# Cross-attention on eight cores: the first sample's inverse root applied to its query products, vectors loaded with the key weights, fillers of 64 columns, factors on GpSimd, last value products a step apart

## The chip, the cores and the metric

One Trainium2 chip, all eight NeuronCores. The batch of 64 samples is split, eight samples to a core, and the cores don't talk to each other. The metric is the device time in microseconds of the slowest core. A core has TensorE (matmuls, with the loading of weights shown as a queue of its own), VectorE (DVE), ScalarE (ACT), GpSimd (POOL), and SyncE (SP), which here only issues transfers.

## The reference

A sample x is 64 channels by 256 positions, its context likewise. Everything is float32.

```python
mu = jnp.mean(input, axis=(1, 2), keepdims=True)
var = jnp.var(input, axis=(1, 2), keepdims=True)
xn = (input - mu) * jax.lax.rsqrt(var + EPS)
xn = xn * gamma[None, :, None] + beta[None, :, None]
q = jnp.einsum('oc,ncs->nos', Wq, xn) + bq[None, :, None]
kv = jnp.einsum('od,nds->nos', Wkv, context) + bkv[None, :, None]
# 8 heads of 64 channels, scale = 64 ** -0.25 on q and on k
att = jax.nn.softmax(jnp.einsum('nhqc,nhkc->nhqk', q * scale, k * scale), axis=-1)
y = jnp.einsum('nhqk,nhkc->nhqc', att, v)
out = jnp.einsum('co,nos->ncs', Wo, y) + bo[None, :, None]
return input + out
```

The mean and the variance of a sample are taken over all its channels and positions.

## The kernel before

**What it multiplies.** The weights of queries and keys are multiplied with each other first (`qk`), and those of values and output too (`u`), so the keys themselves are never formed: the scores are (qk-transformed normalised x, called `t`) times the context, and the values are the context times `u`. The first is a "query product", the second a "value product". The query bias, the key weights and beta give a column `d_col` that is added where the query products are copied out of PSUM.

**Steps.** A core handles 32 steps: 8 samples by 4 blocks (`BLOCKS`) of query rows. A step is: scores in PSUM (TensorE, line 419), their negative row maxima (DVE, 681), exponentials with row sums (ACT, 508), reciprocals (DVE, 687), the division (POOL, 812), a transpose of the probabilities (DVE, 699), and the mixing of values into the output accumulator (TensorE, 442). In turn i of the loop TensorE does the scores of step i + 2, then fillers in turns 0 to 3, value products and query products of later samples, and a quarter of the mixing of the sample before. Score banks and probability slots are reused, so the scores of step k wait for the exponentials of step k - 2.

**Order.** Every engine's order is written out by hand, and engines wait on semaphores. `VALUE_STEPS` says in which turn each value product is issued. It uses the two "shared" PSUM banks, which query products use as well; `SHARED_ORDER` gives the order, and each user waits until the one before has been copied out. The value product of a sample from 1 on is copied by ACT (562), written to DRAM by SP (258) and read back turned, in four transfers (262). SP's queue holds these and the output stores (252) in one order. The last sample's two value products are both in turn 25.

**The head.** SP loads the first two samples' own share for the moments (`x_res_first`), x and the context of sample 0, waits for the weights of queries and keys (two transfers issued by ACT, 574 and 575), and loads the rest. ACT's third transfer is the small `vectors` (gamma, beta and biases), its fourth `wvo`. DVE takes channel moments (604, 609), TensorE sums the means over the channels with a matrix of ones (344), DVE centres, squares and adds (614, 617, 620), TensorE sums again (349), DVE adds EPS (625), POOL takes the power -0.5 (785), DVE multiplies by gamma and the score scale (`factor`, 630) and normalises sample 0 in two parts (639). TensorE then projects the queries of sample 0 (359), and ACT and DVE copy them out (528, 669), the first part for block 0 alone. The same statistics for samples 2 to 7 run during steps 0 to 3; there DVE normalises sample 2 (648), POOL the others (794, 802).

**Fillers.** `keep_busy` issues matmuls of a 128x128 matrix of ones with itself, whose results nobody reads, ahead of the mean's sum (7), the variance's sum (2), the weights' products (3) and the beta biases (1), and in turns 0 to 3 of the loop (3, 3, 3, 1). A float32 matmul is two weight loads and two matmul instructions in the trace.

**TensorE's order in the head** (lines 448 to 464): fillers, mean's sum, fillers, variance's sum, fillers, `query_key_products` (294), `key_biases` (304), filler, `beta_biases` (314), the two parts of the first queries (359), scores of step 0, `output_value_products` (325), scores of step 1, the query products of sample 1 (380).

Of the kernel before, what the change touches and what calls it, by code (L numbers as in the profile page):

```python
# [25 lines left out]
ALU = mybir.AluOpType  # L26
# [22 lines left out]
FIRST_NORMALISED = PAIR + 1  # L49

# [3 lines left out]
KEEP_BUSY = {"mean": 7, "variance": 2, "weights": 3, "qk": 1}  # L54

STEP_FILLERS = {0: 3, 1: 3, 2: 3, 3: 1}
# [12 lines left out]
VALUE_STEPS = [0, 1, 2, 3] + [4 * s - 3 + 2 * o for s in range(2, B - 1) for o in range(2)] + [4 * B - 7, 4 * B - 7]  # L69
# [28 lines left out]
def build(nc, x_res_first, x_first, ctx_first, x_second, x_res_rest, x_rest, ctx_rest, wq, wk, wvo, vectors, out):  # L98
    scratch = nc.dram_tensor("scratch", (B, P, 2, HP, 2 * C), F32, kind="Internal").ap()
    stack = ExitStack()  # L100
    with stack:
# [14 lines left out]
        wk_sb = sb("wk_sb", [P, HP, CK])  # L116
        wvo_sb = sb("wvo_sb", [P, 2, HP, C])
        vec = sb("vec", [P, VECTORS])
# [16 lines left out]
        spread = sb("spread", [P, B])  # L135
# [3 lines left out]
        minus_half = sb("minus_half", [P, B])  # L139
        xhat = sb("xhat", [P, B, S])  # L140
# [38 lines left out]
        mean_sums, var_sums, bias_sum = sums[:, 0:B], sums[:, B:2 * B], sums[:, 2 * B:2 * B + 1]  # L179
# [3 lines left out]
        ctx_first_loaded, ctx_rest_loaded = sem("ctx_first_loaded"), sem("ctx_rest_loaded")  # L183
        x_res_first_loaded, x_res_rest_loaded = sem("x_res_first_loaded"), sem("x_res_rest_loaded")
        vec_loaded = sem("vec_loaded")
        wqk_loaded, wvo_loaded = sem("wqk_loaded"), sem("wvo_loaded")
# [4 lines left out]
        centred_ready, square_ready, spread_ready = sem("centred_ready"), sem("square_ready"), sem("spread_ready")  # L191
        var_summed, variance_ready, rstd_ready = sem("var_summed"), sem("variance_ready"), sem("rstd_ready")
        mean_ready, factor_ready = sem("mean_ready"), sem("factor_ready")
        xhat_first_ready, xhat_second_ready = sem("xhat_first_ready"), sem("xhat_second_ready")
        xhat_third_ready, xhat_rest_ready = sem("xhat_third_ready"), sem("xhat_rest_ready")
# [18 lines left out]
        def wait_query_copied(eng, n):  # L214

            eng.wait_ge(t_copied, n - 1)

# [28 lines left out]
        def _(sync):  # L246
# [22 lines left out]
            sync.wait_ge(wqk_loaded, 2 * 16)  # L269
            sync.dma_start(x_sb[:, 1:2, :], x_second).then_inc(x_second_loaded, 16)  # L270
            sync.dma_start(x_res_sb[:, rest, :], x_res_rest).then_inc(x_res_rest_loaded, 16)
            sync.dma_start(x_sb[:, rest, :], x_rest).then_inc(x_rest_loaded, 16)
            sync.dma_start(ctx_sb[:, 1:, :], ctx_rest).then_inc(ctx_rest_loaded, 16)
# [610 lines left out]
```

## Time and profile before

| | us |
|---|---|
| median of 3 runs | 109.73 (109.59 to 110.04) |
| profiled execution, time | 110.11 |
| profiled execution, span of the slowest core (3) | 108.2 |
| shortest span (core 1) | 103.5 |

| engine, core 3 | busy us | share |
|---|---|---|
| TensorE matmuls | 99.3 | 92% |
| DVE | 88.1 | 81% |
| ACT | 83.8 | 77% |
| POOL | 71.6 | 66% |

The profile is one execution, taken on the slowest core; the span runs from its first to its last instruction. Busy shares are averages over a head of some 18 us, four steps in which the statistics of the other samples are made, some 20 steps in steady order, and a tail. Matmuls are pipelined and their ends are modelled, so two neighbours' durations overlap; the distance between starts tells the rate. In the chain of waits each piece is what released the next one, followed back from the end.

### The profile page before, as it was taken

How to read it: one execution, taken by the hardware profiler on the slowest of the kernel's cores; microseconds unless marked ns; L12 is line 12 of the kernel's file. 1: busy time of each engine (PE TensorE's matmuls, PEld its weight loads, DVE VectorE, ACT ScalarE, POOL GpSimd, SP SyncE). 2: the span in 40 equal slices, each digit the busy share in tenths (PEclk: the TensorE clock that was granted, in tenths of full speed). 3: DMA queues.
4: the chain of work that ended last, by engine and by line, in shares of the span. 5: the costliest groups of instructions: out<-in, count | busy, mean ns of one | idle time of the engine just before them, and what ended most of it. 6: DMA issues, size and time to landing. Idle time of an engine off the chain costs nothing.

```text
span 108.2 us, 2981 instructions; the slowest of 8 cores (103.5 to 108.2 us)
## 1 busy us (share of the span) xinstructions
PE 99.3 (92%) x1118; PEld 77.6 (72%) x1118; DVE 88.1 (81%) x142; ACT 83.8 (77%) x316; POOL 71.6 (66%) x53
## 2 busy tenths in 40 slices
PE   6899999989947999999999999999999959979990
PEld 6799966757724777777777777777777737658980
DVE  0232464999999999999999999999999992999941
ACT  0401229986749999999999999999999978688930
POOL 1024000584996769979997999799797775677810
PEclk9999999999999999999999999999999999999999
DMA  2959950000044400443145432604161525453010
GB/s 43 232 120 220 330 226 0 0 0 0 14 192 125 69 0 6 194 84 109 48 176 117 110 127 80 179 27 192 41 142 43 200 79 139 197 103 97 0 53 26
DMA packets 11373, 11.20 MB, mean 103 GB/s; under 512 B 992, under 2 KB 9952, under 8 KB 11360
## 3 DMA queue, kind: packets, MB, share of 16 engines
q1 hardware_dynamic: 10784, 10.49, 33.0%
q10 hardware_dynamic: 576, 0.53, 1.8%
q8 instruction: 9, 0.15, 0.6%
q14 instruction: 4, 0.03, 0.1%
HBM read 6.82 MB, written 4.19 MB: 102 GB/s over the span
## 4 chain that ended last, share of the span: by engine, by line
PE 65%; DVE 25%; DMA 3%; POOL 2%; issue 2%; DVEq 0%
PE score_banks L419 25%; PE acc_banks L442 23%; DVE neg_max L681 9%; DVE turned L699 7%; PE shared_banks L403 5%; PE shared_banks L380 4%; PE shared_banks L286 3%; DMA x_res_sb<-x_res_first 3%; POOL probs L818 2%; DVE factor L630 2%; DVE moments L604 2%; PE acc_banks L359 1%; DVE turned L709 1%; DVE v L725 1%; PE shared_banks L325 1%
## 5 line engine op out<-in xcount | busy, mean ns | idle before, releaser
L812 POOL TENSOR_TENSOR probs<-probs,recip 128x1024 f32<-128x1024 f32 x30 | 56.8, 1893 | 22.8 <-DVE recip L687 22.5
L508 ACT ACTIVATE probs<-score_banks,neg_max 128x256 f32<-128x256 f32 x128 | 59.9, 506 | 2.9 <-DVE neg_max L681 2.7
L681 DVE TENSOR_REDUCE neg_max<-score_banks 128x4 f32<-128x1024 f32 x32 | 38.8, 1214 | 5.5 <-PE score_banks L419 4.3
L419 PE MATMUL score_banks<-ctx_sb,t 64*128 64x256 f32 x256 | 37.4, 412 | 0.5 <-ACT probs L508 0.5
L699 DVE STREAM_TRANSPOSE turned<-probs 128x1024 f32<-128x1024 f32 x30 | 36.5, 1218 | 0.4
L442 PE MATMUL acc_banks<-turned,v 128*64 128x128 f32 (+1 forms) x576 | 34.1, 266 | 1.1 <-DVE turned L699 0.9
L442 PEld LDWEIGHTS acc_banks<-turned,v 128*64 128x64 f32 x576 | 27.8, 137 | 10.0 <-DVE turned L699 8.3
L508 ACT ACTIVATION_READ_ACCUMULATOR probs<-score_banks,neg_max 128x1 f32 x128 | 30.4, 238 | 0.0
L419 PEld LDWEIGHTS score_banks<-ctx_sb,t 64*128 64x128 f32 x256 | 23.5, 194 | 7.2 <-issue 5.4
L539 ACT ACTIVATE t<-shared_banks,d_col 128x256 f32<-128x256 f32 x26 | 11.3, 511 | 1.6 <-PE shared_banks L380 1.6
L562 ACT COPY v_keys<-shared_banks 128x512 f32<-128x512 f32 x14 | 9.0, 646 | 2.1 <-PE shared_banks L403 2.1
L403 PE MATMUL shared_banks<-u,ctx_sb 64*128 64x256 f32 x56 | 8.7, 387 | 1.2 <-issue 1.2
L380 PE MATMUL shared_banks<-xhat,qk 64*128 64x256 f32 x52 | 8.0, 383 | 1.6 <-DVE xhat L648 1.4
L286 PE MATMUL shared_banks<-ones 128*128 128x128 f32 x32 | 7.9, 416 | 1.0 <-POOL ones L780 1.0
L286 PEld LDWEIGHTS shared_banks<-ones 128*128 128x128 f32 x32 | 6.7, 304 | 1.3 <-POOL ones L780 1.0
L380 PEld LDWEIGHTS shared_banks<-xhat,qk 64*128 64x128 f32 x52 | 4.9, 187 | 2.9 <-DVE xhat L648 1.8
L403 PEld LDWEIGHTS shared_banks<-u,ctx_sb 64*128 64x128 f32 x56 | 5.2, 186 | 2.2 <-issue 1.5
L794 POOL TENSOR_SCALAR xhat<-x_sb,mean,factor 128x256 f32<-128x256 f32 x5 | 6.3, 1269 | 0.2 <-DVE factor L630 0.2
L785 POOL TENSOR_TENSOR rstd<-variance,minus_half 128x2 f32<-128x2 f32 (+1 forms) x2 | 2.1, 1037 | 6.0 <-DVE variance L625 6.0
L687 DVE RECIPROCAL recip<-denom 128x4 f32<-128x4 f32 x31 | 5.1, 163 | 0.0
L604 DVE BATCH_NORM_STATS2 moments<-x_res_sb 128x6 f32<-128x128 f32 x8 | 1.7, 282 | 4.0 <-DMA x_res_sb<-x_res_first 4.0
L518 ACT COPY qk<-score_banks 128x256 f32<-128x256 f32 x1 | 0.4, 373 | 4.9 <-PE score_banks L294 4.9
(62 smaller groups left out, 51.7 us busy)
## 6 DMA issues: line engine op xcount, KB each, us to landing
scratch<-v_keys SPq DMA_DIRECT2D x7, 512.0 KB, 2.8
v<-scratch SPq DMA_DIRECT2D x28, 128.0 KB, 3.3
ctx_sb<-ctx_rest SPq DMA_DIRECT2D x1, 896.0 KB, 9.8
x_sb<-x_rest SPq DMA_DIRECT2D x1, 768.0 KB, 7.6
out<-y SPq DMA_DIRECT2D x8, 64.0 KB, 1.6
x_res_sb<-x_res_rest SPq DMA_DIRECT2D x1, 384.0 KB, 5.8
wvo_sb<-wvo ACTq DMA_DIRECT2D x1, 256.0 KB, 4.7
wk_sb<-wk ACTq DMA_DIRECT2D x1, 128.0 KB, 3.3
```

What stands on the lines that cost most here:

```text
L286: pe.matmul(bank[:, 0:P], ones[:, :], ones[:, :], start=True, stop=True)
L380: mm = pe.matmul(banks[o], qk[r:r + C, j, :, :], xhat[r:r + C, s, :], start=True, stop=True)
L403: mm = pe.matmul(banks[h], stationary, moving, start=True, stop=True)
L419: mm = pe.matmul(score_banks[k % SCORE_SLOTS][:, o, K * half:K * half + K], t[r:r + C, s, BLOCKS * half + j, :, :], ctx_sb[r:r + C, s, :], ...
L442: mm = pe.matmul(acc[s % 2][C * half:C * half + C, QB * steps.start:QB * steps.stop], v[:, s, kb, o, :], turned[:, s % 2, o, kb, half, ste ...
L508: ins = act.activation(probs[:, k % PROB_SLOTS, o, half, :], score_banks[k % SCORE_SLOTS][:, o, K * half:K * half + K], ACT.Exp, bias=neg_ ...
L539: ins = act.activation(t[:, s, :, hp, :], banks[o].rearrange("r (b q) -> r b q", q=QB), ACT.Identity, bias=d_col[:, hp % 2, hp // 2:hp // ...
L562: act.copy(v_keys[:, s % 2, :, :, o, :], shared_banks[:, :, 0:HP * C].rearrange("r t (p c) -> r t p c", c=C)).then_inc(v_copied, 1)
L681: dve.tensor_reduce(neg_max[:, k, :], score_banks[k % SCORE_SLOTS][:, :, :].rearrange("r o (t k) -> r (o t) k", t=2), AX.X, ALU.max, negat ...
L699: dve.transpose(turned[:, s % 2, :, :, :, j, :].rearrange("r o b h q -> r o h b q"), probs[:, k % PROB_SLOTS, :, :, :].rearrange("r o h (b ...
L794: pool.tensor_scalar(xhat[:, s, :], x_sb[:, s, :], mean[:, s:s + 1], factor[:, s:s + 1], ALU.subtract, ALU.mult).then_inc(xhat_rest_ready, 1)
L812: pool.tensor_tensor(rows, rows, recip[:, k, :].unsqueeze(2).broadcast_to([P, 4, K]), ALU.mult).then_inc(probs_ready, 1)
```

## The change

- Sample 0 is centred and multiplied by gamma only (`centre_first`); its inverse root, which now holds the score scale too (the variance is multiplied by 64 after EPS), is applied as the scale of the copies of its query products on ACT and DVE. These wait for `rstd_ready`.
- The key biases and the query and key products come ahead of the variance's sum on TensorE. That sum is two accumulating matmuls, one of the channel variances and one of the squares; the addition on DVE (`spread`) goes. The square multiplies one centred copy in SBUF with a second in PSUM.
- `factor` moves from DVE to POOL, and sample 2 is normalised on POOL. POOL takes the second inverse root and the factors behind divide 1 instead of divide 2, and sample 2 behind divide 2.
- The vectors travel in the transfer of the key weights. The context of sample 1 has its own transfer.
- Fillers have 64 moving columns: 17 ahead of the mean's sum, 2 ahead of the beta biases, 6, 6, 6 and 2 in turns 0 to 3.
- The moments of samples 5 to 7 come behind the first reciprocal. The last sample's second value product is in turn 26.

```diff
-KEEP_BUSY = {"mean": 7, "variance": 2, "weights": 3, "qk": 1}
-STEP_FILLERS = {0: 3, 1: 3, 2: 3, 3: 1}
+KEEP_BUSY = {"mean": 17, "biases": 2}
+STEP_FILLERS = {0: 6, 1: 6, 2: 6, 3: 2}
-VALUE_STEPS = [...] + [4 * B - 7, 4 * B - 7]
+VALUE_STEPS = [...] + [4 * B - 7, 4 * B - 6]
...
             def keep_busy(n, bank=busy_bank):
                 for _ in range(n):
-                    pe.matmul(bank[:, 0:P], ones[:, :], ones[:, :], start=True, stop=True)
+                    pe.matmul(bank[:, 0:C], ones[:, :], ones[:, 0:C], start=True, stop=True)
...
             def sum_spreads(n, samples):
-                pe.wait_ge(spread_ready, n + 1)
-                pe.matmul(var_sums[:, samples], ones[:, :], spread[:, samples],
-                          start=True, stop=True).then_inc(var_summed, 1)
+                pe.wait_ge(square_ready, n + 1)
+                pe.matmul(var_sums[:, samples], ones[:, :], mean_var[:, samples, 1], start=True, stop=False)
+                pe.matmul(var_sums[:, samples], ones[:, :], square[:, samples], start=False, stop=True).then_inc(var_summed, 1)
...
             keep_busy(KEEP_BUSY["mean"])
             sum_means(first)
-            keep_busy(KEEP_BUSY["variance"])
-            sum_spreads(*NORMS[0])
-            keep_busy(KEEP_BUSY["weights"])
             query_key_products()
             key_biases()
-            keep_busy(KEEP_BUSY["qk"])
+            sum_spreads(*NORMS[0])
+            keep_busy(KEEP_BUSY["biases"])
             beta_biases()
...
# ScalarE, copy of the first queries (DVE likewise)
+                act.wait_ge(rstd_ready, 1)
-                                         ACT.Identity, bias=d_col[:, 0, j:j + 1])
+                                         ACT.Identity, bias=d_col[:, 0, j:j + 1], scale=rstd[:, 0:1])
...
-            act.dma_start(wk_sb[:, :, :], wk).then_inc(wqk_loaded, 16)
-            act.dma_start(wq_sb[:, :, :], wq).then_inc(wqk_loaded, 16)
-            act.dma_start(vec[:, :], vectors).then_inc(vec_loaded, 16)
+            act.dma_start(wk_vec_sb[:, :], wk_vectors).then_inc(wk_vec_loaded, 16)
+            act.dma_start(wq_sb[:, :, :], wq).then_inc(wq_loaded, 16)
...
# DVE
                 dve.tensor_tensor(centred[:, samples], mean_var[:, samples, 0], sums, ALU.subtract).then_inc(centred_ready, 1)
+                dve.tensor_tensor(centred_sums[:, samples], mean_var[:, samples, 0], sums, ALU.subtract
+                                  ).then_inc(centred_ready, 1)
...
-                dve.tensor_tensor(square[:, samples], centred[:, samples], centred[:, samples], ALU.mult
+                dve.tensor_tensor(square[:, samples], centred[:, samples], centred_sums[:, samples], ALU.mult
...
-                dve.tensor_scalar(variance[:, samples], var_sums[:, samples], EPS, None,
-                                  ALU.add).then_inc(variance_ready, 1)
+                dve.tensor_scalar(variance[:, samples], var_sums[:, samples], EPS, float(C),
+                                  ALU.add, ALU.mult).then_inc(variance_ready, 1)
...
# GpSimd
+            def join_factor(n, samples):
+                pool.wait_ge(wk_vec_loaded, 16)
+                pool.wait_ge(rstd_ready, n + 1)
+                pool.tensor_tensor(factor[:, samples], rstd[:, samples],
+                                   vec[:, GAMMA:GAMMA + 1].broadcast_to([P, samples.stop - samples.start]), ALU.mult
+                                   ).then_inc(factor_ready, 1)
...
             inverse_root(*NORMS[0])
-            normalise_second()
+            join_factor(*NORMS[0])
+            normalise(1)
             for k in range(STEPS - 2):
                 divide(k)
+                if k == 1:
+                    inverse_root(*NORMS[1])
+                    join_factor(*NORMS[1])
                 if k == 2:
-                    inverse_root(*NORMS[1])
+                    normalise(2)
```

## Rows read from the trace of the kernel before

**Rows 1.** Spans of the cores: span, and mean granted clock.
```profile
core 1: 103.5 us, clock 0.998
core 3: 108.2 us, clock 1.000
```
**Rows 2.** Timeline of core 3, head: start us, us, engine, line, operation, xcount, [idle before].
```profile
0.98 3.36 PE L286 MATMUL shared_banks<-ones 128*128 128x128 f32 x14 [0.98 <-POOL ones L780]
...
4.77 0.59 PE L344 MATMUL acc_banks<-mean_var,ones 128*128 128x2 f32 x2 [0.43 <-DVE mean_var L609]
...
6.00 0.55 PEld L349 LDWEIGHTS acc_banks<-spread,ones 128*128 128x128 f32 x2
...
6.43 1.40 PEld L286 LDWEIGHTS shared_banks<-ones 128*128 128x128 f32 x6
...
6.98 0.73 POOL L785 TENSOR_TENSOR rstd<-variance,minus_half 128x2 f32<-128x2 f32 x1 [6.02 <-DVE variance L625]
...
8.05 0.52 PEld L294 LDWEIGHTS score_banks<-wk_sb,wq_sb 64*64 64x64 f32 x16 [0.23 <-issue]
...
8.44 0.99 PEld L304 LDWEIGHTS score_banks<-vec,wk_sb 64*64 64x64 f32 x16
...
10.17 0.60 PE L314 MATMUL score_banks<-vec,qk 64*64 64x1 f32 x16
...
11.87 0.52 ACT L528 ACTIVATE t<-shared_banks,d_col 128x64 f32<-128x64 f32 x2 [2.67 <-PE shared_banks L359]
...
13.00 1.92 PE L419 MATMUL score_banks<-ctx_sb,t 64*128 64x256 f32 x8
```
**Rows 3.** Timeline of core 1, head.
```profile
4.78 0.53 PEld L286 LDWEIGHTS shared_banks<-ones 128*128 128x128 f32 x4
...
9.61 1.13 PE L419 MATMUL score_banks<-ctx_sb,t 64*128 64x256 f32 x8
```
**Rows 4.** Timeline of core 3, steps 0 to 3.
```profile
18.61 1.13 PE L419 MATMUL score_banks<-ctx_sb,t 64*128 64x256 f32 x8 [0.19 <-ACT probs L508]
...
22.34 1.89 POOL L812 TENSOR_TENSOR probs<-probs,recip 128x1024 f32<-128x1024 f32 x1 [0.29 <-DVE recip L687]
...
22.47 0.91 PE L286 MATMUL acc_banks<-ones 128*128 128x128 f32 x6
...
23.31 0.13 DVE L614 TENSOR_TENSOR centred<-mean_var,acc_banks 128x6 f32<-128x6 f32 x1
...
23.48 0.78 DVE L617 TENSOR_TENSOR square<-centred 128x6 f32<-128x6 f32 x1
...
26.75 0.89 PE L336 MATMUL acc_banks<-vec,wvo_sb 128*64 128x1 f32 x16
...
28.99 1.89 POOL L812 TENSOR_TENSOR probs<-probs,recip 128x1024 f32<-128x1024 f32 x1
...
29.18 1.72 DVE L630 SCALAR_TENSOR_TENSOR factor<-rstd,vec 128x6 f32<-128x6 f32 x1
```
**Rows 5.** Chain of waits, core 3: start us, us, what.
```profile
34.59 1.09 PE acc_banks L442 x16
...
86.08 1.06 PE score_banks L419 x8
87.15 0.43 PE shared_banks L403 x4
87.58 1.16 issue
...
91.58 1.23 DVE neg_max L681
```
**Rows 6.** The reads of `v` from 90 us on (first and last issue), and TensorE's forms, 98 to 103 us.
```profile
L262 SPq DMA_DIRECT2D v<-scratch x4: 568/598/602, 94.2 to 96.1; - x4
...
DMA to landing us min/median/max: 2.8/3.3/3.4
...
L442 PE MATMUL acc_banks<-turned,v 128*64 128x128 f32 x48 | 2.8, 275 | 0.0
```

More of the change, by code:

```diff
@@ L298, in key_biases @@
             def key_biases():
-                pe.wait_ge(vec_loaded, 16)
+                pe.wait_ge(wk_vec_loaded, 16)
                 for hp in range(HP):
@@ L602, in channel_moments @@
             def channel_moments(samples):
-                for s in range(samples.start, samples.stop):
+                for s in samples:
                     dve.bn_stats(moments[:, s, :], x_res_sb[:, s, :]).then_inc(moments_ready, 1)
@@ L635, in normalise_first, with centre_first @@
+            def centre_first(part):
                 dve.wait_ge(x_first_loaded, 16)
+                dve.wait_ge(wk_vec_loaded, 16)
                 dve.wait_ge(mean_ready, 1)
-                dve.wait_ge(factor_ready, 1)
-                for queries in (slice(0, QB), slice(QB, QH)):
-                    dve.tensor_scalar(xhat[:, 0, :].rearrange("r (h q) -> r h q", h=2)[:, :, queries],
-                                      x_sb[:, 0, :].rearrange("r (h q) -> r h q", h=2)[:, :, queries],
-                                      mean[:, 0:1], factor[:, 0:1], ALU.subtract, ALU.mult).then_inc(xhat_first_ready, 1)
@@ L643, in normalise_third @@
-            def normalise_third():
-                s = 2
-                dve.wait_ge(x_rest_loaded, 16)
-                dve.wait_ge(mean_ready, 2)
-                dve.wait_ge(factor_ready, 2)
-                dve.scalar_tensor_tensor(out=xhat[:, s, :], in0=x_sb[:, s, :], scalar=mean[:, s:s + 1],
-                                         in1=factor[:, s:s + 1].broadcast_to([P, S]), op0=ALU.subtract, op1=ALU.mult
-                                         ).then_inc(xhat_third_ready, 1)
+                queries = slice(0, QB) if part == 0 else slice(QB, QH)
@@ L652, in query_bias @@
+                dve.tensor_scalar(xhat[:, 0, :].rearrange("r (h q) -> r h q", h=2)[:, :, queries],
+                                  x_sb[:, 0, :].rearrange("r (h q) -> r h q", h=2)[:, :, queries],
+                                  mean[:, 0:1], vec[:, GAMMA:GAMMA + 1], ALU.subtract, ALU.mult).then_inc(xhat_first_ready, 1)
             def query_bias():
@@ L734, in _ @@
             dve.wait_ge(x_res_first_loaded, 16)
-            channel_moments(first)
+            channel_moments(range(PAIR))
             join_moments(first)
             channel_spread(*NORMS[0])
+            centre_first(0)
             sample_variance(*NORMS[0])
-            dve.wait_ge(vec_loaded, 16)
-            join_factor(*NORMS[0])
-            normalise_first()
+            centre_first(1)
             query_bias()
@@ L751, in _ @@
                 if i == 0:
+                    channel_moments(range(PAIR + 3, B))
                     join_moments(rest)
@@ L860 @@
         "wq": wq,
-        "wk": wk,
+        "wk_vectors": np.concatenate([wk.reshape(P, HP * CK), columns(gamma, beta, bo, L0_xattn_bq, bkv[H * C:])], axis=1),
         "wvo": np.stack([wv, wo], axis=1),
-        "vectors": columns(gamma, beta, bo, L0_xattn_bq, bkv[H * C:]),
     }
```

100 lines of the change are left out of this document (44 added, 56 removed).

## Prediction

> **What bounds the kernel now.** I read the spans of the cores first, because the time is that of the slowest: core 3 ends at 108.2 us, core 1 at 103.5 [rows 1]. The profiled execution took 110.11 us, 1.91 more than its span and 0.38 more than the median of the runs; I make the sum against 110.11 and take 0.38 off at its end.
>
> The timeline of the head shows where the cores part. On core 3 the first scores start at 13.00 us and their eight matmuls take 1.92; on core 1 they start at 9.61 and take 1.13 [rows 2, 3]. The column of the granted clock says 1.00 for both, so I read the clock off the instructions: a 128-column weight load of the fillers takes 0.213 us on core 3 (six in 1.40 us whose last lasts 0.33, so (1.40 - 0.33)/5) and 0.113 on core 1 (four in 0.53, last 0.19) [rows 2, 3]. That is 1.2 GHz against 2.4 GHz.
>
> From the timeline of steps 0 to 3 I take who is late there. From the first scores of step 0 (18.61) to the first mixing (34.59) pass 15.98 us for four steps [rows 4, 5], and DVE is the busy engine: three of its small operations take far longer than their size asks. `square` lasts 0.78 us for 6 columns and ends at 24.26, and the divide on GpSimd that began at 22.34 ends at 24.23; `factor` lasts 1.72 and ends at 30.90, the divide beside it at 30.88. `centred`, the same kind of operation with one operand in PSUM, takes 0.13 in the middle of a divide [rows 4]. So a DVE operation with both operands in SBUF waits here for GpSimd's to end.
>
> From 34.59 the chain of waits is TensorE alone: scores 1.06, a value or query product 0.43, a mixing of 1.02, 2.51 us a step, until a gap of 1.16 at 87.58; then from 91.58 it is DVE [rows 5]. The gap is the second value product of the last sample, put into the same step as the first, waiting for ScalarE to copy the first out of the shared bank.
>
> **The change, part by part.**
>
> *Fillers ahead of the mean.* 7 fillers of 128 columns become 17 of 64. The edit halves the moving operand; the stationary one stays 128x128. What sets the rate is in three rows. Two matmuls with 2 moving columns and 128 stationary ones (line 349) take (6.43 - 6.00)/2 = 0.215 us each between loads, as long as those with 128 moving columns (0.213). Sixteen loads of 64 stationary columns for a single moving one (line 304) take (0.99 - 0.22)/15 = 0.051 each, two at a time on the two halves of the rows, so 0.10 a pair [rows 2]. The time of a short matmul thus goes with its stationary columns, and a 64-column filler costs what a 128-column one does. Each is two instructions. The first 14 matmuls begin between 0.98 and 3.92 (0.98 + 3.36 - 0.42); 20 more at 0.213 make 4.3, and the loads of the mean's sum come at 8.19, behind 34 loads, if the slow level lasts. In the kernel before they began at 4.77. By bounds: if 64 columns cost half, 34 x 0.107 = 3.63, ending at 4.61 (a rival below); I take 0.213, since the row with 2 columns lies beyond 64 on the far side.
>
> *Does the clock rise during them?* No row shows 64-column fillers. On core 3 TensorE goes on at the low level through everything from 4.77, with no idle time longer than 0.23, until past 13.0, though mostly in matmuls with few columns [rows 2]; on core 1 it is high at 4.78, after unbroken 128-column fillers [rows 3]. The 64-column fillers lie between these. I take the low level, as on core 3; the other end is a rival.
>
> *The order behind them.* Query and key products and key biases go ahead of the variance's sum: 8.19 + 2 x 0.213 = 8.62, and they take (8.44 + 0.99) - 8.05 = 1.38, to 10.00. The sum of the variance is now two matmuls, four loads, 0.85: 10.85. Two fillers, 0.85: 11.70. From the beta biases to the copy of the first part pass 11.87 - 10.17 = 1.70: 13.40, against 11.87. The head is later by 1.5 us [rows 2]. Removed with it: DVE's `spread`, `factor` and the wait for the inverse root ahead of the normalising, all of which would have ended earlier. The root is now needed by the copy alone: from the variance's loads to its end pass 6.98 + 0.73 - 6.00 = 1.71, plus 0.43 for the two loads ahead, so 10.00 + 0.43 + 1.71 = 12.14, 1.3 ahead of the copies [rows 2]. If that cover went, each us beyond it would cost one. The copies' scaling, one more DVE subtraction into PSUM (0.13) and the joined transfer of vectors and key weights hide behind the 7.2 us of fillers; so do the transfers that SP issues behind `wait_ge(wq_loaded)`, which come no later than now. Bounds for the head: 1.2 to 1.9.
>
> *Steps 0 to 3.* DVE loses the wait of `square` (0.78 to 0.13), `spread` (0.13, as `centred`), `factor` (1.72) and gains one subtraction (0.13), 2.4 us in all, and it loses the normalising of the third sample on top. GpSimd takes `factor` and this `xhat`, in divides' gaps. TensorE's fillers there go from 10 to 20. Its own work from 18.61 to the first mixing is then: five scores 5.30; 20 fillers x 2 x 0.112 = 4.48, with 0.19 of latency at each of four blocks (the row of six instructions has 0.91, of which 6 x 0.112 is the rate and some overlaps what follows) 0.76; mean and variance 0.66; output biases 0.82 (0.89 less the overlap); four value and two query products 2.58 [rows 4, 5]. Sum 14.6, and 0.1 for a turn of DVE: 14.7, against 15.98. DVE's share would allow 2.4 and more; TensorE comes last now, and the gain is 1.3. Bounds: 2.0 if the added fillers fall into gaps, 0.6 if GpSimd's two small operations (0.73 us is the root's row, 0.13 DVE's nearest) both push a divide that DVE waits for.
>
> *Last values a step apart.* Without the gap the scores of step 28 start at 86.08 + 2.51 = 88.59 plus the moved product; by 2.51, 2.51 and 2.08 a step DVE's maxima can begin at 89.7 and are then paced by DVE (2.33) from the second on, where now they begin at 91.58: 1.7 at the last maximum [rows 5]. The moved product is followed by its copy, the write to DRAM and four reads; the last is issued at 96.1 and lands 3.3 later, 99.4, and is needed at 98.48 + 2.7 = 101.2 now, 99.5 then [rows 5, 6]. That issue stands behind an output store rather than behind the copy, so it moves little. Bounds 0.9 to 1.75; I take 1.7.
>
> Sum: 110.11 + 1.5 - 1.3 - 1.7 = 108.6; less 0.38 gives 108.3 in rounded terms. With the ends of all three parts the forecast's own range is 107.4 to 109.8.
>
> **A rule weighed.** The Trainium skill, "TensorE: Matmul & The Clock Gate" (Part 1), holds that the array's slow clock is the default and that sustained TensorE activity releases it. By that rule 17 fillers in a row would bring every core to the high level before the mean's sum. Core 3's unbroken but short-columned stretch speaks against it. Nothing in the sum rests on this.
>
> **The rivals.**
>
> 1. *The 64-column fillers do raise the clock on every core* by the time they end at about 8.0 (the rule above gives this). Behind them, all at 0.113: 8.0 + 0.22, products and biases 0.8, variance 0.45, fillers 0.45, and from beta biases to first scores 1.7, as on core 1: 11.6, which is 2.0 behind core 1. Core 1's span, 103.5, is 4.7 below core 3's [rows 1, 3]. 110.11 - 4.7 + 2.0 - 1.3 - 1.7 - 0.38 = 104.0. For it: uninterrupted fillers on core 1. Against it: core 3.
>
> 2. *A 64-column filler costs half.* They end at 4.61 and the mean is summed at 4.77 as now. Products to 6.58, variance 7.43, fillers 7.86, copies 9.56: 2.3 earlier; steps 0 to 3 gain 1.9. 110.11 - 2.3 - 1.9 - 1.7 - 0.38 = 103.8. Against it stand the 2-column rows.
>
> 3. *Slower: the slow clock lasts into step 0 and 1.* After the new fillers TensorE's level rises a stretch later than it does now on core 3, where the scores of 18.61 take 1.13 again [rows 4]. One step of TensorE (scores 1.06, six fillers 1.53, value 0.43) would take twice as long, 3.0 us more, and TensorE is what bounds these steps after the change. 108.3 + 3.0 = 111.3. It decides from 1.4 us of such work on (108.3 against 109.73). For it: the short matmuls from 4.77 on brought no rise on core 3. Against it: what follows them, from the first queries to the second scores, is the same sequence as now, and that is where core 3 rose.
>
> **How the numbers follow.** Forecast 0.62, rival 1 0.15, rival 2 0.10, rival 3 0.13. The likeliest is 108.3. With its own range 107.4 to 109.8 it holds too little for 8 in 10; taking in rivals 1 and 2 gives 103.7 to 109.9, which leaves out rival 3 and the forecast's edge. A measurement of this kernel can tell about 0.5% from no change, so faster means below 109.18 and slower above 110.28. Of the forecast's 0.62 about 0.49 lie below, 0.11 within, 0.02 above; with the rivals: faster 0.74, same 0.12, slower 0.14.
>
> **What the profile after would show.** Right: loads of the mean's sum near 8.2 on every core, weight loads of line 286 still 0.33 long at the low level, first copies near 13.4; no DVE operation over 0.3 us between the maxima of steps 1 and 3; first mixing at about 34.8; no gap between the last value products; spans of the cores within 1.5 us of each other. Rival 1 shows loads of 0.19 in the later fillers, rival 2 matmuls 0.107 apart, rival 3 loads of 0.33 beyond step 0. Wrong in the tail: TensorE waiting for `v` of sample 7 ahead of its first mixing.

## The result and the profile after

The changed kernel takes 113.19 us (median of 4 runs, 113.01 to 113.37) against 109.87 (109.59 to 110.04) for the kernel before beside it, 1.030 times as long. A fifth run took 111.43; it is the only one of the five in which no core's clock came out at 0.985 or below. Taken over 111.43, 113.01 and 113.08 the ratio is 1.024, with an interval of 1.013 to 1.035. So the kernel is slower, where faster was forecast; whether by more than 2% is open. Both 113.19 and 111.43 lie outside the range of 103.7 to 109.9. The profiled execution took 113.08. In three groups of the runs below (e1 to e4, e9 to e12, e18) other causes held one or more pairs of cores at a lower clock, whatever the kernel; of those I compare spans of undisturbed cores, and a time is some 1.8 us over the longest span.

Spans of the cores, to be held against [rows 1]:

```profile
core 0: 109.8 us, clock 1.000
core 4: 111.3 us, clock 0.985
core 7: 109.1 us, clock 1.000
```

Before, spans lay between 103.5 and 108.2; now they are 109.1 to 111.3, and 109.1 is slower than the slowest of before. Five cores of eight (1 to 4 and 6) show a clock of 0.984 or 0.985, the others 1.000. In the other runs it was four cores, two, one, and in the run of 111.43 none.

The timeline of the slowest core's head (start us, us, engine, line, operation, xcount, [idle before]) answers to [rows 2]:

```profile
0.98 7.33 PEld L300 LDWEIGHTS shared_banks<-ones 128*128 128x128 f32 x34 [0.98 <-POOL ones L769]
...
8.19 0.55 PEld L359 LDWEIGHTS acc_banks<-mean_var,ones 128*128 128x128 f32 x2
...
8.75 0.52 PEld L309 LDWEIGHTS score_banks<-wk_vec_sb,wq_sb 64*64 64x64 f32 x16
...
10.14 0.50 PEld L365 LDWEIGHTS acc_banks<-mean_var,ones 128*128 128x128 f32 x2
...
11.02 1.09 PE L300 MATMUL shared_banks<-ones 128*128 128x64 f32 x4
...
11.51 0.77 POOL L774 TENSOR_TENSOR rstd<-variance,minus_half 128x2 f32<-128x2 f32 x1 [10.54 <-DVE variance L631]
12.04 0.52 PEld L329 LDWEIGHTS score_banks<-wk_vec_sb,qk 64*64 64x64 f32 x16
...
13.74 0.70 ACT L534 ACTIVATE t<-shared_banks,d_col,rstd 128x64 f32<-128x64 f32 x2 [3.84 <-PE shared_banks L375]
...
14.87 1.92 PE L426 MATMUL score_banks<-ctx_sb,t 64*128 64x256 f32 x8
```

34 loads in 7.33 us, the last of them 0.33 long, are (7.33 - 0.33) / 33 = 0.212 us each: the narrow filler costs what the wide one did, and the level is 1.2 GHz to the end, as 0.213 was on [rows 2]. On no core do these loads get shorter. The first scores come at 14.87, 1.87 later than at 13.00.

Steps 0 to 3, same view, against [rows 4]:

```profile
20.48 1.14 PE L426 MATMUL score_banks<-ctx_sb,t 64*128 64x256 f32 x8 [0.65 <-ACT probs L513]
...
25.85 0.16 DVE L625 TENSOR_TENSOR square<-centred,acc_banks 128x6 f32<-128x6 f32 x1
...
29.25 0.20 POOL L780 TENSOR_TENSOR factor<-rstd,wk_vec_sb 128x6 f32<-128x6 f32 x1
```

`square` takes 0.16 where it took 0.78, in the middle of a divide on GpSimd (24.63 to 26.52), and `factor` takes 0.20 on GpSimd where it took 1.72 on DVE. The tail stands in the chain of waits of the same core (start us, us, what), against [rows 5]:

```profile
20.48 1.14 PE score_banks L426 x8
...
30.83 0.63 PE shared_banks L411 x4
...
35.71 1.08 PE acc_banks L449 x16
...
91.05 0.43 PE shared_banks L411 x4
91.48 1.02 PE acc_banks L449 x16
92.51 1.09 PE score_banks L426 x8
...
93.62 1.22 DVE neg_max L673
...
98.27 2.77 PE acc_banks L449 x48
101.04 2.50 issue
103.54 5.37 PE acc_banks L449 x128
108.91 0.03 issue
108.94 0.35 DVE y L723
```

From the scores of step 2 (20.48, where [rows 4] has 18.61; the prediction calls that row the first scores of step 0, but means the same stretch) to the first mixing pass 15.23 us, 0.75 less than the 15.98 of before. The gap of 1.16 at 87.58 [rows 5] is gone. But there is a new one of 2.50 at 101.04, ahead of the mixing of sample 7, and the 128 matmuls behind it take 5.37 us. Core 0, whose clock held, has a longer gap and a shorter piece behind it:

```profile
100.71 2.79 issue
103.50 3.97 PE acc_banks L449 x128
```

Why they wait is in the transfers (rows of core 4's timeline, then its line of the reads, then the granted clock on its page, in 40 slices of the span):

```profile
89.37 0.65 ACT L568 COPY v_keys<-shared_banks 128x512 f32<-128x512 f32 x1
...
91.65 0.68 ACT L568 COPY v_keys<-shared_banks 128x512 f32<-128x512 f32 x1
...
92.69 0.43 SPq L270 DMA_DIRECT2D scratch<-v_keys  x1
...
96.93 2.54 SPq L274 DMA_DIRECT2D v<-scratch  x4
...
103.13 0.77 DVE L709 STREAM_TRANSPOSE turned<-probs 128x256 f32<-128x256 f32 x2
```

```profile
L274 SPq DMA_DIRECT2D v<-scratch x4: 569/612/613, 96.9 to 98.9; - x4
...
DMA to landing us min/median/max: 3.2/3.6/4.6
```

```profile
PEclk9999999999999999999999999999999999999589
```

The last read is issued at 98.85 and lands 4.6 later, at 103.45; the mixing begins at 103.54. The transposed probabilities of the last step are ready by 103.90 against 104.18 before, so without the wait this core would have ended some 0.3 us earlier than the slowest of before (an estimate from these two times).

### The profile page after: what moved, and what is told of

It reads as the page before. It is cut to its first block, busy times and chain, and to the rows that moved or that the text cites. A ratio compares the mean times of both kernels' runs of the same rounds, so it can differ in the third digit from the quotient of the medians.

```text
span 111.3 us, 3061 instructions; the slowest of 8 cores (109.1 to 111.3 us)
## 1 busy us (share of the span) xinstructions
PE 104.2 (94%) x1154; PEld 84.7 (76%) x1154; DVE 85.6 (77%) x139; ACT 83.6 (75%) x316; POOL 72.8 (65%) x56
## 4 chain that ended last, share of the span: by engine, by line
PE 90%; issue 3%; DVE 3%; ACT 2%; POOL 0%; POOLq 0%
PE acc_banks L449 30%; PE score_banks L426 29%; PE shared_banks L300 9%; PE shared_banks L411 6%; PE shared_banks L391 5%; PE acc_banks L300 3%; ACT probs L513 2%; PE acc_banks L375 1%; DVE neg_max L673 1%; DVE turned L691 1%; PE shared_banks L340 1%; PE shared_banks L375 1%; PE acc_banks L365 1%; PE acc_banks L351 1%; PE score_banks L319 1%
## 5 line engine op out<-in xcount | busy, mean ns | idle before, releaser
L513 ACT ACTIVATE probs<-score_banks,neg_max 128x256 f32<-128x256 f32 x128 | 60.7, 535 | 1.3 <-DVE neg_max L673 1.0
L449 PE MATMUL acc_banks<-turned,v 128*64 128x128 f32 (+1 forms) x576 | 35.6, 275 | 3.0 <-issue 2.5
L449 PEld LDWEIGHTS acc_banks<-turned,v 128*64 128x64 f32 x576 | 29.2, 146 | 11.9 <-DVE turned L691 7.6
L426 PE MATMUL score_banks<-ctx_sb,t 64*128 64x256 f32 x256 | 36.9, 407 | 0.8 <-ACT probs L513 0.6
L513 ACT ACTIVATION_READ_ACCUMULATOR probs<-score_banks,neg_max 128x1 f32 x128 | 34.3, 268 | 0.0
L568 ACT COPY v_keys<-shared_banks 128x512 f32<-128x512 f32 x14 | 9.6, 683 | 3.7 <-PE shared_banks L411 3.7
L300 PE MATMUL shared_banks<-ones 128*128 128x64 f32 x50 | 10.2, 389 | 1.0 <-POOL ones L769 1.0
L300 PEld LDWEIGHTS shared_banks<-ones 128*128 128x128 f32 x50 | 9.7, 298 | 1.3 <-POOL ones L769 1.0
L791 POOL TENSOR_SCALAR xhat<-x_sb,mean,factor 128x256 f32<-128x256 f32 x7 | 8.5, 1220 | 0.2 <-POOL factor L780 0.2
```

The lines of the kernel that those rows point to most:

```text
L300: pe.matmul(bank[:, 0:C], ones[:, :], ones[:, 0:C], start=True, stop=True)
L426: mm = pe.matmul(score_banks[k % SCORE_SLOTS][:, o, K * half:K * half + K], t[r:r + C, s, BLOCKS * half + j, :, :], ctx_sb[r:r + C, s, :], ...
L449: mm = pe.matmul(acc[s % 2][C * half:C * half + C, QB * steps.start:QB * steps.stop], v[:, s, kb, o, :], turned[:, s % 2, o, kb, half, ste ...
L513: ins = act.activation(probs[:, k % PROB_SLOTS, o, half, :], score_banks[k % SCORE_SLOTS][:, o, K * half:K * half + K], ACT.Exp, bias=neg_ ...
L568: act.copy(v_keys[:, s % 2, :, :, o, :], shared_banks[:, :, 0:HP * C].rearrange("r t (p c) -> r t p c", c=C)).then_inc(v_copied, 1)
L791: pool.tensor_scalar(xhat[:, s, :], x_sb[:, s, :], mean[:, s:s + 1], factor[:, s:s + 1], ALU.subtract, ALU.mult).then_inc(xhat_rest_ready, 1)
```

## The experiments

**The step apart, undone (e1, e17).** Both are this kernel:

```diff
-VALUE_STEPS = [...] + [4 * B - 7, 4 * B - 6]
+VALUE_STEPS = [...] + [4 * B - 7, 4 * B - 7]
```

> The changed kernel with the last sample's two value products back in turn 25. Theory (the moved product makes the last values land late, TensorE waits 2.5 us for them and then runs part of the last mixing at the low clock, 3.6 us in all): the wait shrinks to under 1 us, the gap of 1.2 us ahead of the second product returns, 110.7 to 111.5 us, slower than the kernel before by the 1.1 us that the first mixing is later (35.7 against 34.6). Rival (the later head alone costs the time, and the move is a gain of 1.4): 114.6 us.

> The changed kernel with its last values together, once more, since the first time nearly all of its runs were disturbed: undisturbed cores then had spans of 108.6 to 109.8. Theory: the step apart costs this kernel what the wait of 2.5 us and the slow clock behind it cost, less what it saves: the time is 110.8 to 111.6, some 1.5 to 2.4 us below the changed kernel (113.19) and still above the kernel before (109.97) by the head's. Rival: 112.6 or more.

e1: undisturbed spans 108.6 to 109.8, and one of 110.3. e17: 111.18 us (111.12 to 111.64; before beside it 109.83), spans 108.7 to 109.3 in its profile. The edit that was to gain 1.7 costs the changed kernel 113.19 - 111.18 = 2.0 at the median, and only 0.25 in its fifth run (111.43), where no core's clock fell. No run of the changed kernel is below e17's median. Undone, the kernel is still 1.3 slower than before. The chain of core 1 in e17 has no gap and no slow stretch:

```profile
99.32 2.77 PE acc_banks L449 x48
102.09 0.03 issue
102.12 4.18 PE acc_banks L449 x128
```

**The same step in the kernel before (e2)**, the opposite edit to its line 69.

> The kernel before with the last value product moved to turn 26 and nothing else. In it the cores are up to 5 us apart, and its reads land some 8.2 us behind the write to DRAM, against 10.7 in the changed kernel, where all cores run in step. Theory (landing late needs both, the move and the slower transfers of cores in step): values land at 99.5 to 100.5, TensorE waits under 1 us, 108.2 to 109.3 us. Rival (the move alone makes them late): a wait of 2 us or more and 111 us or above.

Undisturbed cores ended at 101.6 to 103.0 where those of before beside it ended at 103.1 to 104.0; the slower kind, at 106.3 to 106.6, where before has 107.0 to 108.2. So the step gains about 1 us there, the lower end of the prediction's bounds. The times (109.24 at best, 109.86 at the median) missed the 108.2 to 109.3 expected in a disturbed group. The step is not bad as such.

**What is in the 2.0: the wait or the clock (e6, e13).**

```diff
                 elif i == STEPS - 1:
+                    wait_value_out(pe, len(VALUE_ITEMS) - 1)
+                    for _ in range(16):        # 8 in e13
+                        pe.matmul(busy_bank[:, 0:P], ones[:, :], ones[:, :], start=True, stop=True)
                     mix(B - 1, slice(0, BLOCKS // 2), [0, 1, 2, 3])
```

> The changed kernel with 16 fillers of 128 columns (two passes each) on TensorE where it waits for the values of sample 7, ahead of the first half's mixing. My theory: the wait stays (the last of the values lands at about 103.4 us as before the edit), but the granted clock no longer falls to 1.2 GHz in the stretch behind it, so that the 128 matmuls of the last mixings take about 3.8 us in place of 5.37 on cores 1 to 4 and 6: their spans fall from 111.2 to 109.5, and the time to 111.2 to 111.9. Rival (the fall has another cause than the idle stretch, as the load of all eight cores at once): the 5.37 us stay, and the time is 112.8 to 113.5, or more by what the fillers push.

> The changed kernel with 8 fillers of 128 columns in TensorE's wait for the values of sample 7, where the run with 16 took 3.77 us for them and passed the landing by some 1.5 us. 8 take 1.9 us, less than the wait (2.5 us). Theory (the cost of the tail is the wait plus the slow clock that it brings): the values land at 103.0 to 103.5 as before, mixing starts there, the 128 matmuls take 3.9 us in place of 5.37, the spans are 109.2 to 110.0 and the time 111.2 to 112.0. Rival (the fillers delay something else, or the clock falls all the same in the rest of the wait): 112.6 or more.

e6 took 112.92, e13 111.90 (111.42 to 112.26). The chain of core 1, first of e6, then of e13:

```profile
101.10 3.77 PE shared_banks L498 x32
104.87 3.91 PE acc_banks L449 x128
```

```profile
101.14 1.98 PE shared_banks L498 x16
103.12 3.91 PE acc_banks L449 x128
```

With fillers in the wait the 128 matmuls take 3.91 instead of 5.37, and the clock of every core is 0.999 or more. 16 were too many: they end 1.7 behind the landing at 103.2, which gave all back. So e6 missed its 111.2 to 111.9 and fell into the band of its rival, though the 3.91 speaks against that rival. 8 fit, and 1.3 us come off. The slow stretch is thus 1.3 of the 2.0 (1.8 by the fifth run of the changed kernel), and the wait the rest.

**Why the write takes 4.2 us.** The write of the last values to DRAM lands 4.22 us after its issue on core 4, 4.1 to 4.5 on all eight, where the kernel before needed 2.7 to 3.4 (2.88 on core 3). In the landings of its 16 parts, 15 are there by 2.8 to 3.2 us and one is late by over a microsecond. In that window there is one packet of another kind (DMA view of 92.6 to 95.6 us: queue, packets, MB, share; then issues with their us to landing), and the same view of core 3 of before, 90 to 94.5 us, has none of queue q8:

```profile
q8 instruction: 1, 0.02, 3.1%
...
scratch<-v_keys SPq DMA_DIRECT2D x1, 512.0 KB, 4.2
```

```profile
scratch<-v_keys SPq DMA_DIRECT2D x1, 512.0 KB, 2.9
```

It is a fetch of 16 KB of instructions (one packet of the queue q8, marked instruction), which took 1.48 us from 93.16 on. That it sat on one of the 16 DMA engines is read from the one late part. In the kernel before it comes 7.1 us or more behind the write's issue, on every core. I tried to move it in two ways.

*e8*: 16 matmuls of next to no work ahead of the fillers, two fillers fewer.

```diff
-KEEP_BUSY = {"mean": 17, "biases": 2}
+KEEP_BUSY = {"mean": 15, "biases": 2}
...
+            tiny(16)       # 16 x matmul(busy_bank[0:32, 0:1], ones[:, 0:32], ones[:, 0:1])
             keep_busy(KEEP_BUSY["mean"])
```

> The changed kernel with TensorE's instruction count shifted and its work kept: 16 matmuls of 32 stationary columns and one moving column stand ahead of the head's fillers (two passes each), and 15 fillers in place of 17 follow. TensorE's later instructions are thereby 28 matmuls and as many weight loads further on in its stream, and the 16 KB fetch that lay at 93.2 us, on top of the spill of the last values (92.7 to 96.9), falls about 2.3 us earlier, ahead of it. My theory (one of the 16 DMA engines was held up by that fetch): the spill lands 2.7 to 3.0 us after its issue in place of 4.2, the last read of the values about 1.3 us earlier at about 102.1, TensorE waits 1.2 us in place of 2.5, and the time is 111.0 to 112.0. Rival (the spill takes long because eight cores spill at once): it stays at 4.1 to 4.4 us and the time at 112.8 to 113.5.

The fetch did not come earlier: it went along with the tail's instructions (0.4 to 1.3 us behind the write's issue on six cores, where the write took 3.7 to 4.5; on the other two it was ahead, and the write took 3.3 to 3.5, with no part late). So the edit failed in what it was to do. The time, 112.15, lies between the bands of the two theories. In the profiled run the waits were 0.7 to 2.3 us, where the changed kernel had 1.7 to 2.8, and no core fell to the slow clock; in the slowest of the four runs (113.94) one did.

*e4* has 7 fillers in place of 17 ahead of the mean; *e9* has these 7 and 10 of the empty matmuls, which brings TensorE's instruction count back to that of the changed kernel.

> The changed kernel with 7 instead of 17 fillers ahead of the mean's sum, of 64 columns. Theory (0.427 us a filler at the low clock): the sum comes at 4.3 to 4.8 us, when the channel means are there, first scores 3.4 us earlier at 11.4, all cores still slow in the head; 109.3 to 110.3 us if the tail's wait stays 2.5 us. Rival (a filler costs half): 2.1 us earlier, 111 us.

> The changed kernel with 7 in place of 17 fillers ahead of the mean's sum, as in the run with 7 alone, and 10 matmuls of 32 stationary columns and one moving column ahead of them, so that TensorE's instruction count is that of the changed kernel again (20 passes of some 0.06 us each, most of them hidden by the wait for the mean). In the run with 7 alone the 16 KB instruction fetch had moved off the spill of the last values, which landed 2.8 us after its issue. My theory (the fetch holds up one of the 16 DMA engines, and its place follows from the count): the fetch is back at 0.4 to 1.1 us behind the spill's issue on most cores, one of the spill's 16 parts lands 1.2 us or more behind the other 15, the spill takes 4.0 to 4.4 us, and the time is 0.7 to 1.5 us above the run with 7 alone (109.4 to 110.3 against 108.7). Rival (the spill was slow because of when the eight cores do it): it takes 2.7 to 3.0 us as with 7 alone, and the time is within 0.4 us of it. If the fetch does not come back to its place, the spill says nothing and I expect 2.8 us.

In e4 the fetch is 4.3 to 6.1 us behind the write's issue, and the write takes 2.7 to 3.1 us on seven of eight cores (3.7 on the eighth). In e9 it is back at the same place among TensorE's instructions as in the changed kernel (behind 1951 to 1967 of 2412 in both), 0.4 to 0.9 behind the issue on all eight cores; 15 parts land by 2.7 to 3.3, the last at 3.7 to 4.1 (5.2 on one core). The same view of core 0, e4, then e9:

```profile
q1 hardware_dynamic: 363, 0.62, 53.8%
...
scratch<-v_keys SPq DMA_DIRECT2D x1, 512.0 KB, 2.9
```

```profile
q8 instruction: 1, 0.02, 2.4%
...
scratch<-v_keys SPq DMA_DIRECT2D x1, 512.0 KB, 3.7
```

Twenty passes with next to no work in them make a write almost 90 us later 1.1 us longer (4.04 against 2.95, means of eight cores). The mean is at the lower edge of the 4.0 to 4.4 expected, and far from the rival's 2.7 to 3.0: it is the fetch. One core of e12 (below) says the same: there the fetch came 0.9 behind the issue and the write took 4.2 with one late part, where the other seven had it 2.3 or more behind and took 2.8 to 3.4. e9's undisturbed spans are 104.8 to 106.7, e4's 103.0 to 105.3; 0.5 of that difference is the head, where the empty matmuls were less hidden than I expected (first scores at 11.82 against 11.28 in the mean of the cores). The Trainium skill, "DMA: Bandwidth & Descriptors" (Queues, rings and completion order), says that a DMA engine takes turns between its queues, but by whole packets. The traces agree: one engine's part is late by about the length of one 16 KB packet, the other fifteen are not.

**The head: number and width of the fillers.** e4 above also answers for the number: its best run took 107.0 us, below the 109.3 to 110.3 expected. Of the 6.2 us less than 113.19, 3.8 are the head (the mean's sum loads at 4.4 and the first scores start at 11.03 on core 0); the rest is the tail, where the wait shrank to 0.3 to 1.8 us and the clock held. The width alone, at 17:

```diff
-                    pe.matmul(bank[:, 0:C], ones[:, :], ones[:, 0:C], start=True, stop=True)
+                    pe.matmul(bank[:, 0:P], ones[:, :], ones[:, :], start=True, stop=True)
```

> The changed kernel with 128 moving columns in the same number of fillers (17, 2, 6, 6, 6, 2). Theory (a filler's time is that of its 128 stationary columns, and its moving columns only matter for the clock): the mean's sum is not later than 8.2 us, the clock is high on every core before 8 us, first scores near 11.6 instead of 14.9, 109 to 110.5 us with the wait for the last values still there. Rival (128 columns cost twice what 64 cost): mean's sum at 15 us, 119 us or so. Rival (moving columns don't matter for the clock): no difference, 113.2.

Better than expected: best run 106.58 (median 108.42), and every core's loads shrink between 3.9 and 6.9 us. Core 3:

```profile
0.98 6.69 PEld L300 LDWEIGHTS shared_banks<-ones 128*128 128x128 f32 x34 [0.98 <-POOL ones L769]
7.59 0.30 PEld L359 LDWEIGHTS acc_banks<-mean_var,ones 128*128 128x128 f32 x2
```

The opposite edit, narrow fillers in the kernel before (those of turns 0 to 3 as well as the head's, since one helper issues both):

> The kernel before with one part of the change alone: the head's fillers move 64 columns in place of 128, their count as it was. My theory: a filler's price is its 128 stationary columns (0.213 us at the slow clock at either width), so nothing is won by the narrower form, and what it changes is the clock: no core's weight loads rise from 0.33 us ahead of 12 us, where cores 1, 5, 6 and 7 of before rose between 4 and 8.5 us. All eight cores then come out like cores 0 and 3 of before, the copies of the last values within 1 us of each other, and the time, which is the slowest core's, is 109.7 to 110.5. Rival (a narrower filler is cheaper): mean's sum loads 2 us or more earlier than 8.2 on the slowest core and the time is under 108.5.

110.07 us, ratio 1.001 (0.998 to 1.004), all spans of the profiled run 106.7 to 108.1 and none below 106.7 in any run, as expected: no core is early any more, where before had some at 103.5 in nearly every run. The time does not show it, since it is the slowest core's. Three cores of the profiled run also fell to half of the granted clock between 26.7 and 34.0, in the steps that hold the other narrow fillers.

**The width with 7, and both placements at 7, 12 and 17 wide fillers.** e7 together and e11 apart have 7, e16 together and e14 apart 12 (e10 is e14's kernel in an earlier group with spans of 101.1 to 103.7 where undisturbed), e12 together and e3 apart 17.

> The changed kernel with three of its parts undone or reset: the last values together at the step where both kernels' first half stood, fillers of 128 columns, and 7 in place of 17 ahead of the mean's sum. My theory: the head is no longer bound by the fillers, TensorE finds the values landed before it comes to mix them, and the end is its own work: spans of 103.5 to 105, the time 106.0 to 107.5, below both kernels. Rival (the apart placement gains in itself what it gained in the kernel before, 0.8 to 1.5 us): with the values together this ends at 108 or later, behind the same kernel with them apart (107.0).

> The kernel with 7 fillers of 128 columns ahead of the mean's sum, which ended at 107.96 with the last values together, here with them a step apart. My theory: apart gains where the values have landed in time and the fetch is off the spill (the count is that of the run with 7 narrow fillers, where it was off it): 0.5 to 1.3 us less than together, 106.7 to 107.5. Rival (apart loses whenever the cores run in step): 108 or more.

> The changed kernel with two of its parts undone: fillers of 128 columns, and the last values together (17 fillers ahead of the mean's sum as in both kernels). The count has the fetch close to the spill as in the changed kernel, but the values are not waited for. Theory: the head's gain of the early clock remains (3 us and more on the slowest core against the changed kernel), the tail is TensorE's own work: 106.5 to 108.0. Against the same kernel with the values apart (108.42, its best run 106.58) within 0.7 us, since what apart gains the wait takes back. Rival (apart is the better placement there too): 108.8 or more.

> The kernel with 12 fillers of 128 columns ahead of the mean's sum and the last values a step apart once more, since the kernel before beside it was disturbed in every run; its undisturbed cores had spans of 101.1 to 103.7. Expected: the early clock on every core, the fetch behind the spill (2.7 us for the spill), the last reads landed when TensorE comes to them or up to 1.2 us later; spans up to 103.7, the time 104.8 to 106.5, a ratio to before of 0.955 to 0.97. Rival (one core stays at the slow clock until 12 us and sets the time): 107 to 108.

> The changed kernel with 12 wide fillers (105.29 with the last values a step apart), here with the last values together. Theory (with every core early and the fetch behind the spill, the apart placement gains what it gained in the kernel before, 0.8 to 1.6 us): 106.0 to 107.0. Rival (the placement is worth nothing since the reads are waited for): within 0.4 us of 105.29.

| wide fillers | together | apart |
|---|---|---|
| 7 | 107.96 us; spans to 107.1 | best 107.87; undisturbed spans to 106.1 |
| 12 | 105.92 (105.67 to 106.42) | **105.29 (104.65 to 105.36)** |
| 17 | undisturbed spans 103.7 to 105.5 | best 106.58; undisturbed spans 102.3 to 105.3 |

With 7, some cores still rise only at 13 to 14 us; in e7 the other five rose at 4 to 5 and fell back from about 8 to 11. e7 missed its 106.0 to 107.5 by that, the placement can't be told from the noise of it, and e11's expectation is neither met nor refuted. With 12 every core rises by 7.2 us. In e14 the fetch comes 2.8 us or more behind the write's issue, and the write takes 2.7 to 3.1. Apart gains 0.63 there, less than the 0.8 to 1.6 expected and more than the rival's 0.4; the two runs were taken in different groups, so this figure is weak. e14 beats both kernels: 0.956 (0.952 to 0.960) of before. In the chain of its core 1 the wait of the tail is still there, but short (0.3 to 1.6 on all cores), and the clock holds:

```profile
91.87 2.77 PE acc_banks L449 x48
94.64 0.83 issue
95.47 3.97 PE acc_banks L449 x128
```

**The kernel before with the same 12 (e18).**

```diff
-KEEP_BUSY = {"mean": 7, "variance": 2, "weights": 3, "qk": 1}
+KEEP_BUSY = {"mean": 12, "variance": 2, "weights": 3, "qk": 1}
```

> The kernel before with 12 in place of its 7 fillers (of 128 columns) ahead of the mean's sum. The run that was meant to do this left the number at 7 and so ran the kernel before once more. If a core's clock stays at the slow level, 24 passes end at 0.98 + 24 x 0.213 = 6.1 us and the mean's sum is 1.3 us later than in the kernel before. Theory (what sets the slowest core of before is that its clock rises only at 13 us, and longer unbroken wide fillers raise it earlier): all eight cores rise ahead of 8 us, spans of 103.2 to 105.0, the time 105.3 to 107.0. One of the seven runs of the kernel before on the last chip had all its cores at 103.2 to 103.7 and took 105.63. Rival (the changed order behind the fillers is what makes the rise certain): some core still rises late, and the time is 109.5 or more, later than before by the fillers. Against the changed kernel with 12 wide fillers (105.29 apart, 105.92 together) the difference is what the rest of the change is worth.

(e15, meant as this one, had left the number at 7; as a second run of the kernel before it took 109.86.) All eight cores rise ahead of 7.1 us. The times (109.33 at best) say little; the undisturbed cores' spans are 104.0 to 105.5, which makes an estimate of about 107.3. So the number alone gives the kernel before, whose fillers are wide already, some 2.5 us, and the rest of the change another 1.4 (e16) to 2.0 (e14), by the same estimate.

## Why the prediction was wrong

**The failed step is "Last values a step apart".** It forecast a gain of 1.7, bounds 0.9 to 1.75, and a last read that "moves little" from 99.4. The read landed at 103.45 on core 4. Against 99.48 that is 3.97, which divides so: head and steps 1.11 (35.71 against 34.59); the write's issue 0.28 more (92.69 - 91.30 - 1.11); the write itself 4.22 against 2.88, 1.34; the last read 4.60 against 3.38, 1.22, with 0.02 of rounding. The last two were taken over from before as constants. The reason given for "moves little", the output store ahead in SP's queue, holds for the write's issue. But the sentence speaks of the last read's issue, and that waits for the write: it went from 96.1 to 98.85. TensorE came for the values at 101.04, near the 99.5 + 1.1 that the step gave. Thus the gain was made by everything but this transfer, and the transfer set the end. It had 1.7 us in hand in the kernel before and 0.1 by the prediction's own figures (99.4 against 99.5). The cost was a wait of 2.50 and, on five cores, 1.4 to 1.5 us of slow clock behind it (5.37 to 5.51 against 3.97). The prediction named the wait as the sign of an error in the tail but gave it no chance and no price; its bounds held no loss. Undone, the kernel takes 111.18 (e17), 2.0 less. Of the 4.9 us between 108.3 and 113.19, 3.7 lie in this step, 0.4 in the head and 0.55 in steps 0 to 3.

The fetch's share (about 1.1 of the 1.34) is shown by e4 against e9. Why the reads take 4.6 in place of 3.4 is not. All cores of the changed kernel read within 0.5 us of each other, and that is my guess, but no run separates it, and e2 speaks against it: its cores read up to 5.5 us apart, and the last reads took 3.6 to 4.7. The 3.4 was core 3's alone; in the same profile of the kernel before the eight cores' last reads took 3.06 to 4.68 (mean 3.5), in the changed kernel 3.91 to 4.60 (mean 4.3). So the term rested on one sample, and part of its miss may be chance.

**The head** was right in kind and 0.4 too small. Narrow fillers cost their stationary columns (0.212), the mean's sum loads at 8.19 as forecast to the hundredth, and all cores stay slow. 1.5 was forecast and 1.87 came out (first copies at 13.74 where 13.40 was forecast, first scores at 14.87 against 13.00): the order behind the fillers costs 0.14 more (10.14 against 10.00), and the beta biases come at 12.04, not 11.70; most of that comes behind the two fillers, and what it is no run separates.

**Steps 0 to 3** gained 0.75 where 1.3 was forecast (bounds 0.6 to 2.0). DVE's waits went as said. TensorE's sum was 14.7 and is 15.23: the four value products take 0.63 each there, with the two query products 3.46 in all for my 2.58, since I had taken the 0.43 of the steady steps; scores and fillers came out 0.5 cheaper.

**The rivals.** 1 (narrow fillers raise the clock everywhere) fell: 7.3 us of them without a break left all eight cores at 1.2 GHz, and so did the 7 of e5, while wide ones were followed by the fast clock on every core (at 3.9 to 6.9 us in e3, by 7.2 us in e14, e16 and e18). The rule weighed from the Trainium skill, "TensorE: Matmul & The Clock Gate" (Part 1), agrees with the traces for the wide fillers and not for the narrow ones. 2 (half the price) fell by the same 0.212. 3 (the slow clock lasts into steps 0 and 1) fell: the scores of step 1 at 17.78 take 1.19 us. The slower outcome came from a place where I had no rival at all. Two sums of the prediction are off too, and neither would have saved it: 110.11 + 1.5 - 1.3 - 1.7 - 0.38 is 108.2, and the ends of its three parts give 107.2 to 110.1 in place of 107.4 to 109.8.

The sum by what was measured: 109.87 + 1.87 - 0.75 = 110.99, near e17's 111.18 with the values together, plus 2.0 for the tail: 113.0, against 113.19 (the 2.0 is itself the difference to e17, so only the 110.99 is a test).

## What to carry to other kernels

When an edit brings compute forward in a tail, list the transfers that it waits for with their slack, and price them with the longest duration seen on any core, not the one of that place: with before's 4.68 in place of 3.4 the last read would have come behind TensorE in the forecast. Of two fillers that cost the same, take the one behind which the clock was seen to rise on every core, here the wide one, and only as many as end before the work behind them is ready. Once several cores share the time of the slowest, an edit that makes all of them the same can look like nothing (e5), and one that lifts only the slow ones is worth the whole difference (12 wide fillers).

## What the runs showed of the hardware

- TensorE's instructions are fetched during the run, 16 KB at a time, 0.9 to 1.9 us for the one nearest the last write (changed kernel, e8, e9). A transfer in 16 parts that meets one has a single late part: 3.7 to 5.2 us for 512 KB (changed kernel, e9), where e4 and e14 took 2.7 to 3.1 on 15 of 16 cores. Which transfer is hit moves with the number of TensorE's instructions, not in proportion: 20 load and matmul pairs fewer (e4) moved the fetch from 0.4 to 1.1 us behind the write's issue to 4.3 to 6.1, 28 more (e8) left it there on six cores.
- The column count of the moving operand, 64 or 128, makes no difference to the time of such a float32 filler (0.212 and 0.213 us at 1.2 GHz), but with 64 no core rose during the head's fillers (changed kernel, e4, e5, e8, e9). With 128 every core rose during 17 of them (e3) and during or just behind 12 (by 7.2 us: e14, e16, e18); with 7 only some did (before, e7).
- A TensorE idle for 2.50 us lost its fast clock in the stretch behind on core 4 of the changed kernel, and on four others of its cores after shorter gaps (2.03 us on core 6), while cores 0 and 5 kept it behind 2.79 and 2.56 us: the length of the gap alone does not say which. With gaps of 0.3 to 1.6 us (e14) and with the gap filled (e6, e13) it fell on no core, and in e8's profile it held behind gaps of up to 2.3.
